# Gates of u and z: Tanh on ScalarE and a product on VectorE become one Silu on ScalarE; the places of the work dealt out anew

## The edit

ScalarE writes silu(u) and silu(z) from TensorE's bank straight to `u2` and `sz2`, with one Silu for each pair of channel blocks. VectorE's eight gating operations a group, the tiles `uth` and `zth` and their semaphores are gone, as are the factors 1/2 and 1/4 in `wx` and `wf`. z's four Silu stand in two steps (27 and 29), two in each; u's stand in four. The tables of places are dealt out anew, and `ON_DVE` has 22 steps where it had 20, so GpSimd multiplies by C in 10 steps instead of 12. Semaphore declarations and changed counts of the preparation are left out here.

```diff
--- before.py
+++ after.py
@@ -41,31 +41,31 @@
 
 
 AT_STATS, AT_RSTD, AT_NORM, AT_T0, AT_ROUND, ROUND_STEPS = 0, 1, 2, 3, 5, 8
-AT_A, AT_Z_GATE, AT_R, AT_R_GATE, AT_HV, AT_H, AT_T = 0, 2, 3, 4, 5, 6, 7
-AT_X1, AT_RSTD2, AT_NORM2, AT_TURN2 = 28, 28, 29, 31
-
-
-
-AT_U = (0, 4, 9, 13)
-U_TAPS, U_TANH, U_GATE = 1, 2, 2
-AT_X, X_KEEP = 17, 0
-AT_DT = (19, 20, 22, 23)
-
-AT_Z = (26, 27, 28, 29)
-AT_LN = 26
-AT_DELTA = (26, 27, 28, 29)
-AT_CAP = (27, 29)
+AT_A, AT_Z_GATE, AT_R, AT_R_GATE, AT_HV, AT_H, AT_T = 0, 2, 2, 4, 5, 6, 7
+AT_X1, AT_RSTD2, AT_NORM2, AT_TURN2 = 28, 29, 31, 31
+
+
+AT_U = (1, 6, 9, 12)
+U_TAPS, U_SILU = 1, 2
+AT_X, X_KEEP = 15, 3
+AT_DT = (19, 20, 21, 22)
+
+AT_Z = (23, 27, 28, 29)
+Z_SILU = (27, 27, 29, 29)
+AT_LN = 25
+AT_DELTA = (25, 27, 28, 29)
+AT_CAP = (26, 29)
 
 
 AT_GATE3 = 2
-AT_OUT = (2, 2, 3, 3, 3, 3, 5, 8)
-AT_ADD = 9
-
-
-
-ON_DVE = (0, 2, 4, 6, 9, 10, 12, 14, 15, 17, 18, 20, 21, 23, 24, 26, 27, 28, 29, 31)
+AT_OUT = (3, 3, 4, 5, 5, 5, 6, 9)
+AT_ADD = 10
+
+
+
+ON_DVE = (1, 2, 3, 4, 5, 6, 8, 9, 12, 13, 15, 17, 18, 20, 21, 23, 25, 26, 27, 28, 29, 31)
 ON_POOL = tuple(n for n in range(STEPS) if n not in ON_DVE)
-LATE_C = (2, 4, 6, 9, 20, 21, 23, 24, 26, 28, 31)
+LATE_C = (2, 4, 8, 17, 23, 27, 28)
 N_DVE, N_POOL = len(ON_DVE), len(ON_POOL)
 
 
@@ -159,8 +159,6 @@
         xnT = sb("xnT", [P, F, W])
 
         u_sb = sb("u_sb", [P, 2, W])
-        uth = sb("uth", [P, 2, W])
-        zth = sb("zth", [P, 2, W])
         u2 = sb("u2", [P, 2, C, W])
         sz2 = sb("sz2", [P, 2, C, W])
         delta = sb("delta", [P, C, W])
...
@@ -684,7 +680,7 @@
 
             def wf_kept(use):
                 act.wait_ge(s_fused, N_WIN + 1 + use + 1)
-                fn(wf[:, 2 * use:2 * use + 2, :], wf_bank(use), ACT.Copy, scale=0.25).then_inc(s_kept, 1)
+                fn(wf[:, 2 * use:2 * use + 2, :], wf_bank(use), ACT.Copy).then_inc(s_kept, 1)
 
             def split_cb(n):
                 blk = slice(2 * DI + n * 512, 2 * DI + (n + 1) * 512)
@@ -762,11 +758,10 @@
                     act.wait_ge(u_mm, NU * g.n + p + 1)
                     wait(act, conv_mm, NU * g.n + p)
                     fn(u_sb[:, :, :], pb[:, :, :], ACT.Copy).then_inc(u_kept, 1)
-                if n - U_TANH in AT_U:
-                    p = AT_U.index(n - U_TANH)
+                if n - U_SILU in AT_U:
+                    p = AT_U.index(n - U_SILU)
                     act.wait_ge(conv_mm, NU * g.n + p + 1)
-                    wait(act, u2_done, NU * g.n + p)
-                    fn(uth[:, :, :], pb[:, :, :], ACT.Tanh, scale=0.5).then_inc(u_tanh, 1)
+                    fn(u2[:, g.par, 2 * p:2 * p + 2, :], pb[:, :, :], ACT.Silu).then_inc(u2_done, 1)
                 if n == AT_X + X_KEEP:
                     act.wait_ge(x_mm, g.n + 1)
                     fn(dt_sb[0:DR, :], pb[2 * NS:2 * NS + DR, 0, :], ACT.Copy).then_inc(dt_done, 1)
@@ -791,11 +786,13 @@
                     act.wait_ge(sp_exp, NU * g.n + NU)
                     for cs in (slice(0, 2), slice(2, C)):
                         fn(du[:, cs, :], du[:, cs, :], ACT.Ln, bias=1.0).then_inc(sp_ln, 1)
-                if n - 1 in AT_Z:
-                    p = AT_Z.index(n - 1)
-                    act.wait_ge(z_mm, NU * g.n + p + 1)
-                    wait(act, z_done, NU * g.n + p)
-                    fn(zth[:, :, :], z_bank(p), ACT.Tanh, scale=0.5).then_inc(z_tanh, 1)
+                for p in range(NU):
+                    if n == Z_SILU[p]:
+                        act.wait_ge(z_mm, NU * g.n + p + 1)
+                        if p == 0:
+
+                            wait(act, out_mm, g.n - 1)
+                        fn(sz2[:, g.par, 2 * p:2 * p + 2, :], z_bank(p), ACT.Silu).then_inc(z_done, 1)
 
             def decay(g, n):
                 c, q = divmod(n, NQ)
...
@@ -935,20 +931,6 @@
                     nc.vector.tensor_scalar(cw[:, k, :], ident[:, :], col("convw", k), None, ALU.mult)\
                         .then_inc(s_diag, 1)
 
-            def proj(g, n):
-                if n - 1 in AT_Z:
-                    p = AT_Z.index(n - 1)
-                    dve.wait_ge(z_tanh, NU * g.n + p + 1)
-                    if p == 0:
-                        wait(dve, out_mm, g.n - 1)
-                    stt(sz2[:, g.par, 2 * p:2 * p + 2, :], zth[:, :, :], 1.0,
-                        z_bank(p), ALU.add, ALU.mult).then_inc(z_done, 1)
-                if n - U_GATE in AT_U:
-                    p = AT_U.index(n - U_GATE)
-                    dve.wait_ge(u_tanh, NU * g.n + p + 1)
-                    stt(u2[:, g.par, 2 * p:2 * p + 2, :], uth[:, :, :], 1.0, pb[:, :, :],
-                        ALU.add, ALU.mult).then_inc(u2_done, 1)
-
             def cap(g, part):
 
                 cs = slice(0, 2) if part == 0 else slice(2, C)
@@ -1008,8 +990,6 @@
                             diagonals(c)
                     if fuse == "win" and n == AT_WIN[N_WIN]:
                         split_cu()
-                    if pr:
-                        proj(pr, n)
                     if pr and n in AT_CAP:
                         cap(pr, AT_CAP.index(n))
                     if sc and n in LATE_C:
```

More of the change, by code:

```diff
@@ L227, in build @@
         conv_mm = sem("conv_mm")
-        u_tanh = sem("u_tanh")
         u2_done = sem("u2_done")
         z_mm = sem("z_mm")
-        z_tanh = sem("z_tanh")
         z_done = sem("z_done")
@@ L286, in build @@
         N_CONST = 8
-        N_PREP = 15
+        N_PREP = 14
         N_WIN = F * (2 * DI // 512)
@@ L854, in _ @@
             nc.vector.tensor_scalar(u5h[:, :, :], u5h[:, :, :], 0.5, None, ALU.mult).then_inc(s_prep, 1)
-            nc.vector.tensor_scalar(wx[:, :, :], wx[:, :, :], 0.5, None, ALU.mult).then_inc(s_prep, 1)
             tt(bz[:, :], col("w3b", 0, F), col("u3b", 0, F), ALU.add).then_inc(s_prep, 1)
@@ L858, in _ @@
             tt(bv[:, :], col("w5b", 0, F), col("u5b", 0, F), ALU.add).then_inc(s_prep, 1)
-            dve.wait_ge(s_prep, 9)
+            dve.wait_ge(s_prep, 8)
             nc.vector.tensor_scalar(bz[:, :], bz[:, :], 0.5, None, ALU.mult).then_inc(s_prep, 1)
@@ L864, in _ @@
             for k in range(2, K):
-                dve.wait_ge(s_prep, 10 + k)
+                dve.wait_ge(s_prep, 9 + k)
                 tt(ksum[:, :], ksum[:, :], ident[:, k * CD:(k + 1) * CD], ALU.add).then_inc(s_prep, 1)
```

## The computation

```python
x = x + gnn(layernorm(x), adj, adj, ...)      # 3 rounds of z, r = sigmoid, hv = tanh
h = layernorm(x) @ W_fc1.T + b_fc1            # 512
u, z = split(h @ W_in.T)                      # 1024 each
u = silu(causal_conv4(u) + conv_b)
dt, B, C = split(u @ W_xproj.T)               # 32, 16, 16
delta = softplus(dt @ W_dt.T + b_dt)
A = -exp(A_log)
# over the positions: state (1024 channels, 16 states)
s_t = exp(delta_t * A) * s_(t-1) + (delta_t * u_t) * B_t
y_t = sum_states(s_t * C_t)
y = (y + u * D) * silu(z)
x = x + (y @ W_out.T) @ W_fc2.T + b_fc2
```

## Baseline

| | |
|---|---|
| time, median of 3 runs | 4162.7 us (4159.7 to 4163.16) |
| time of the profiled execution | 4160.17 us |
| its span | 4158.1 us |
| VectorE busy | 3631.7 us (87%) |
| GpSimd busy | 3668.7 us (88%) |
| ScalarE busy | 2700.5 us (65%) |
| TensorE matmul busy | 3588.1 us (86%) |
| mean granted TensorE clock | 0.932 |

### Profiler output for the unedited kernel

One profiled execution on the slowest core, in us unless ns is written; L12 is line 12 of the kernel. 1 busy time (PEld: TensorE's weight loads), 2 busy tenths in 40 slices (PEclk: granted clock), 3 DMA queues, 4 the chain that ended last, 5 costly groups with the idle time before them and its releaser, 6 DMA issues.

```text
span 4158.1 us, 60062 instructions
## 1 busy us (share of the span) xinstructions
PE 3588.1 (86%) x21344; PEld 2442.6 (59%) x21344; DVE 3631.7 (87%) x3013; ACT 2700.5 (65%) x6083; POOL 3668.7 (88%) x1868
## 2 busy tenths in 40 slices
PE   6788888989888989888898988898988889888864
PEld 3666555666555666655566665566666556666531
DVE  2179999999999999899999989999998999998988
ACT  2366676666666766666666666666666766666664
POOL 0089999999999999999999999999999999998998
PEclk9999999999999999999999999999999999998976
DMA  2044344343444344334434344434443443434442
GB/s 102 13 104 102 96 108 107 86 114 89 110 105 108 84 105 110 99 98 106 106 86 115 90 109 105 109 83 105 106 104 96 108 107 84 115 90 107 105 107 56
DMA packets 404300, 409.30 MB, mean 98 GB/s; under 512 B 42237, under 2 KB 390654, under 8 KB 403488
## 3 DMA queue, kind: packets, MB, share of 16 engines
q1 hardware_dynamic: 404000, 405.48, 38.4%
HBM read 320.38 MB, written 76.55 MB: 95 GB/s over the span
## 4 chain that ended last, share of the span: by engine, by line
PE 42%; DVE 24%; ACT 17%; POOL 9%; issue 8%; DMA 0%; DVEq 0%; SPq 0%; POOLq 0%; ACTq 0%
PE gb L461 13%; DVE dA L974 8%; PE pb L556 7%; ACT dA L813 7%; DVE hs L974 6%; POOL dbu L1054 6%; PE yp L619 5%; DVE hc L984 5%; PE yp L633 4%; PE pb L529 3%; PE pb L579 3%; POOL hs L1071 3%; PE pb L591 2%; PE gb L491 1%; ACT du L793 1%
## 5 line engine op out<-in xcount | busy, mean ns | idle before, releaser
L1054 POOL TENSOR_TENSOR dbu<-du,bc 128x1024 f32<-128x1024 f32 x1024 | 2407.6, 2360 | 231.0 <-DVE hs L974 195.6
L813 ACT ACTIVATE dA<-d,par 128x256 f32<-128x256 f32 x4096 | 1706.1, 466 | 699.3 <-DVE hc L984 502.8
L974 DVE TENSOR_TENSOR_SCAN dA<-dA,dbu 128x1024 f32<-128x1024 f32 x640 | 1462.7, 2286 | 56.3 <-POOL dbu L1054 54.3
L974 DVE TENSOR_TENSOR_SCAN hs<-dA,dbu 128x1024 f32<-128x1024 f32 x384 | 876.7, 2283 | 81.1 <-PE yp L619 55.4
L1071 POOL TENSOR_TENSOR hs<-hs,bc 128x1024 f32<-128x1024 f32 x384 | 906.4, 2360 | 1.1 <-DVE hs L974 1.1
L984 DVE TENSOR_TENSOR hc<-dA,bc 128x1024 f32<-128x1024 f32 x640 | 782.3, 1222 | 17.9 <-PE yp L619 1.3
L529 PE MATMUL pb<-xnT,win 128*128 128x256 f32 x1536 | 451.4, 427 | 172.3 <-ACT xnT L757 168.1
L556 PE MATMUL pb<-u_sb,cw 128*128 128x256 f32 (+3 forms) x2048 | 488.2, 385 | 28.2 <-ACT u_sb L764 26.6
L529 PEld LDWEIGHTS pb<-xnT,win 128*128 128x128 f32 x1536 | 299.4, 213 | 286.2 <-ACT xnT L757 182.1
L556 PEld LDWEIGHTS pb<-u_sb,cw 128*128 128x128 f32 x2048 | 377.3, 193 | 121.9 <-ACT u_sb L764 65.4
L619 PE MATMUL yp<-hc,ksum 128*32 128x256 f32 x5120 | 417.8, 399 | 15.9 <-DVE hc L984 15.9
(11 more groups left out here) (143 smaller groups left out, 4573.6 us busy)
## 6 DMA issues: line engine op xcount, KB each, us to landing
du<-du_rows SPq DMA_DIRECT2D x1024, 128.0 KB, 3.2
d<-d_rows SPq DMA_DIRECT2D x1024, 128.0 KB, 2.8
bc<-bc_rows SPq DMA_DIRECT2D x256, 128.0 KB, 2.9
d_rows<-delta SPq DMA_DIRECT2D x32, 768.0 KB, 3.8
du_rows<-du SPq DMA_DIRECT2D x32, 768.0 KB, 6.5
xin<-in_x SPq DMA_DIRECT2D x32, 256.0 KB, 7.1
x1b<-x SPq DMA_DIRECT2D x32, 256.0 KB, 2.3
du_rows<-du SPq DMA_DIRECT2D x32, 256.0 KB, 2.1
```

Source lines behind the costliest of these rows:

```text
L813: last = fn(dA[:, n % 2, r, :], d4[:, qt % 2, c % CQ * R + r, :], ACT.Exp, scale=col("alog", n * R + r))
L974: nc.vector.tensor_tensor_scan(dst, a, dbu[:, n % 2, :, :].rearrange("p s w -> p (s w)"), 0.0, ALU.mult, ALU.add).then_inc(scanned, 1)
L1054: tt(dbu[:, n % 2, :, :], du4[:, qt % 2, c % CQ * R:c % CQ * R + R, :], bc[:, g.par, 0, q, :].unsqueeze(1).to_broadcast([P, R, W]), ALU.mu ...
```

## Forecast, written ahead of the run

VectorE and GpSimd were taken to set the pace. VectorE's 3.0 us saving less some 0.5 us of waiting gave 2.5 us a body, x 32 = 80 us, so 4162.7 - 80 = 4083 us, range 4005 to 4205.

## Measured

The edit cost 2.4% of the run time.

The changed kernel takes 4262.5 us (4259.3 to 4263.9), the kernel before 4162.4 us: ratio 1.0245, interval 1.0232 to 1.0257. It is 100 us slower.

What follows compares the result with a forecast made beforehand.

Steps and rivals of the forecast that it cites:

- The busy times: Per body of 32 steps: VectorE net 3.0 us less work, GpSimd 4.7 us less, to about 111 and 110 us.
- The loads' number: On ScalarE, Silu needs its own table: six pairs of table loads a body, 1.28 us a load, 15.4 us more.
- The loads' price: Most table loads on ScalarE hidden by dA's two slots and the new places; 0.5 to 1 us of new waiting a body.
- The pace: In the steady bodies VectorE and GpSimd set the pace, about 114 us busy each of 124; net gain 2.5 us a body.
- The places as free: New places put Silu steps where VectorE spends about 7 us on two scans with products; no cost given for them.
- The other side: Each load pair delays the next Exp about 1 us past dA's slack: +96 us, 4259 us; slower by over 0.2%: chance 0.22.

## Afterwards

### Why the prediction was wrong

The forecast was 4083 us, 80 us faster; the measured time is 4262.5 us, 100 us slower, outside the range of 4005 to 4205.

**The main cause.** With the new places TensorE's granted clock is at its lower level when the graph network's third round computes its gates. In steps 19 to 21 of each body of 32 scan steps TensorE has 9.2 us of work at full clock where it had 10.0, in small products (33 rows, or 32 columns) with a gap of 0.86 us, 0.35 before, at the turn of h. In these steps its granted clock falls from 1.0 to 0.5 in three bodies of four, and in all of them it is low in steps 22 to 24, for 8.0 us in the mean (about 1 us before the change). In one ordinary body the third round's gate products take 5.8 us where they took 3.9; ScalarE stands 2.7 to 3.6 us before the tanh that reads them, which the new places also put one step earlier, with the next Exp behind it, and the scan waits for that Exp. These three steps take 12.7 us instead of 9.5 in the mean of the steady bodies, about 100 us over the 32. With six matmuls on zeros, as fillers, ahead of each state sum of steps 16 to 22, the places unchanged, the clock stays at 1.0, the steps take 9.8 us and the kernel 4164.3 us: 98 of the 100 us are back. With the clock still low there but half of the gate product left out, the kernel took 4158.0 us. The same fillers in the kernel before cost it 80 us.

That the low clock costs the time is shown by these runs. That thinner work brings it down is in line with them, but which part of it does is not shown: for some 8 us up to the fall both kernels run the same products in the same order, with only that gap different, and one body of the kernel before fell to 0.79 and 0.77 with the same products and gap as its neighbours.

The Trainium skill, in "TensorE: Matmul & The Clock Gate", section "What's actually happening", says that the clock is set by how busy the array has been lately, with the two levels 1.2 and 2.4 GHz. The traces agree that there are two levels (1.13 and 2.07 us for the same four matmuls), and the run with the fillers agrees on the direction.

**Point by point.**

- *The busy times.* VectorE was to lose 3.0 us a body and GpSimd 4.7. Measured: 74 us and 148 us in all, 2.3 and 4.6 a body. Right for GpSimd; VectorE's is a quarter smaller.
- *The loads' number.* Six more pairs a body at 1.28 us: ScalarE ran 376 more instructions and was busy 511 us longer, 16 us a body against the 15.4 forecast. Right.
- *The loads' price.* Most hidden, 0.5 to 1 us a body. Measured with Tanh in Silu's places, which takes the loads away alone: 4258.2 against 4262.5 us, 0.1 us a body. Right in kind, even smaller. It holds for these places, and with the low clock: Silu with all places of before, eight pairs of loads a body, took 4309.8 us, 149 us more than the kernel before. The Trainium skill, in "ScalarE: Activation LUTs", section "What ACT_TABLE_LOAD costs", gives 1283 ns for a load and some 1380 ns of drain beside it. The load is as the traces have it; of a drain they show nothing: Exp ends, the load starts 0.01 us later, and Silu follows it at once.
- *The pace.* "VectorE and GpSimd set that pace between them", so 2.5 us less of VectorE is 2.5 us less of body. This is the step that failed. Busy shares of 87 and 88% were read as the bound. The chain of waits that ended last in the kernel before, which I had in front of me, had 42% on TensorE and 24% on VectorE. With the new places alone, and VectorE still doing its gating products, the kernel took 4267.4 us; VectorE is busy 148 us less in the changed kernel, and the time is 5 us less: at these places the saving on VectorE is off the path. Even with the clock restored the time is 4164.3 us, no gain; the fillers have a price of their own in this, which is not known at these places.
- *The places as free.* The forecast took the new places only as shelter for the loads and gave their other effects no term. This failed too, and it sets the sign: by themselves, without Silu, they give 4267.4 us, 107 us more than the kernel before.
- *The other side.* The strongest rival, that each pair of loads delays the next Exp past the slack of dA's two slots, was given 4259 us. The number is nearly what was measured and the mechanism is not: with all twelve loads a body gone the scans still waited 198 us for Exp (205 with them) and the time fell by 4 us. Its number came true by luck.

**What stays open.** How much the loads would cost with the clock up was not run; in the run with the fillers VectorE still waited 132 us for dA (12 us in the kernel before). Nor is it separated which of the new places (delta's projections at 19 to 22 in a row, the x projection two steps earlier, z's first at 23) thinned TensorE's work; none of the places put back by itself gave anything back (the read of z's gate 4364.8 us, the deal of products 4385.0 us, the second norm 4262.9 us), and the projections' places were not put back alone.

### What to carry to other kernels

When places are dealt out anew in a kernel that several engines share, look at TensorE's granted clock stretch by stretch, before and after: unchanged matmuls whose busy time grows are the sign, though not the measure: here it grew by 100 us for 100 us lost, but by 69 for 107 with the new places alone. Before a wait for one engine is blamed on new work in its stream, look at what it itself stood waiting for, and take the new work away alone. And count a saving on an engine only if the chain of waits runs through it; a busy share of 87% doesn't say so.

### What the runs showed of the hardware that I had not expected

- More matmuls can make a kernel faster: 1344 extra ones, six at a time in 0.8 us, took 98 us off.
- In the 11.2 us stretch in which the clock falls TensorE idles only 0.9 us; what it did before the fall was small products and a gap of 0.86 us. In the kernel before one body fell into it too, with a gap of 0.35 us (clock 0.79 and 0.77, body 126.5 us against 122.8), and every third of its later bodies had 0.85 in steps 19 to 21 at no cost to steps 22 to 24, which took 9.5 us as in the others.
- The clock's state repeats from body to body: in the changed kernel about every fourth body kept 1.0 through steps 19 to 21 and took 125.1 us, the others 126.5 to 127.0 us, though all run the same instructions.
- Silu and Tanh from TensorE's bank take the same time (a median of 597 ns each); only the switch of tables adds to ScalarE's time.
